# Early-fusion kernel, text stage: the second-layer tile in front of the value matmuls, and the row maximum first on VectorE

### What is the reference?

```python
for i in range(N_LAYER):
    qkv = h @ c_attn_w[i] + c_attn_b[i]
    q, k, v = jnp.split(qkv, 3, axis=-1)
    ...
    w = jnp.einsum('bhqd,bhkd->bhqk', q, k) * scale
    w = w * causal + -10000.0 * (1.0 - causal)
    w = w + ext_mask
    p = jax.nn.softmax(w, axis=-1)
    a = jnp.einsum('bhqk,bhkd->bhqd', p, v)
    a = a.transpose(0, 2, 1, 3).reshape(B, S, D)
    a = a @ c_proj_w[i] + c_proj_b[i]
    n = layernorm(h + a, ln1_w[i], ln1_b[i])
    m = gelu(n @ c_fc_w[i] + c_fc_b[i]) @ mlp_proj_w[i] + mlp_proj_b[i]
    h = layernorm(n + m, ln2_w[i], ln2_b[i])
```

### What was edited?

On TensorE, in items 0, 2, 3 and 4, `down` is issued before `value` and no longer behind it. On VectorE the second norm is split into its sum (which reads bank 7) and the rest; the order in an item becomes maximum, sum, value, shift, rest, where it was value, maximum, shift, sum with rest. Item 6 already had `down` ahead; the other items have no `down`. No instruction is added or removed.

```diff
@@ TensorE
+                    if i in (0, 2, 3, 4) and is_group(t + DOWN_AT[i][0]):
+                        down(t + DOWN_AT[i][0], DOWN_AT[i][1])
                     if is_group(t):
                         value(t, i)
-                    if i in (0, 2, 3, 4) and is_group(t + DOWN_AT[i][0]):
-                        down(t + DOWN_AT[i][0], DOWN_AT[i][1])
                     if i == 0 and is_group(t):
                         queries_keys(t, 1)
@@ VectorE
-            def second_norm(s, j):
-                m, l, k = tile_rows(j), s // GROUPS, (NTL * s + j) % 2
+            def second_sum(s, j):
+                m = tile_rows(j)
                 need(dve, ml_ps, s, j + 1)
                 need(dve, nb_ok, s, j + 1)
                 need(dve, u2_ok, s, j)
                 V.tensor_tensor(r2[0:m, :], bank[7][0:m, 0:D], nb[0:m, j, :], ALU.add).then_inc(r2_ok.sem, 1)
+
+            def second_scale(s, j):
+                m, l, k = tile_rows(j), s // GROUPS, (NTL * s + j) % 2
                 need(dve, r2_ok, s, j + 1)
                 V.bn_stats(st2[0:m, :], r2[0:m, :]).then_inc(st2_ok.sem, 1)
...
                     if i == 6 and is_group(t - 1):
-                        second_norm(t - 1, 1)
+                        second_sum(t - 1, 1)
+                        second_scale(t - 1, 1)
+                    if is_group(t):
+                        maximum(t, i)
+                    if i in (0, 2, 3, 4) and is_group(t + DOWN_AT[i][0]):
+                        second_sum(t + DOWN_AT[i][0], DOWN_AT[i][1])
                     if is_group(t):
                         value(t, i)
-                        maximum(t, i)
                         if i not in POOL_SHIFT:
                             shift(t, i)
                     if i in (0, 2, 3, 4) and is_group(t + DOWN_AT[i][0]):
-                        second_norm(t + DOWN_AT[i][0], DOWN_AT[i][1])
+                        second_scale(t + DOWN_AT[i][0], DOWN_AT[i][1])
```

### Where does the old version spend its time?

How to read it: one execution, slowest core, us unless ns; L and a number is a source line. 1 busy time by engine, 2 the same in 40 slices (tenths; PEclk the granted TensorE clock), 3 DMA queues, 4 the chain that set the end, 5 groups by cost and what they waited for, 6 DMA issues and landing times.

```text
span 2055.0 us, 65576 instructions
## 1 busy us (share of the span) xinstructions
PE 1900.9 (93%) x24910; PEld 1421.2 (69%) x24910; DVE 1516.1 (74%) x3818; ACT 1336.7 (65%) x3004; POOL 1299.6 (63%) x1746
## 2 busy tenths in 40 slices
PE   5899999999999999999999998778999999999976
PEld 3777777777777777777777776545666666666554
DVE  4788888888889888888988885557665656565631
ACT  1387777777777777777777763066666756676641
POOL 5787777777777777777777775435454535444431
PEclk8799999999999999999999999799999999999989
DMA  6000000100010000100000002286555455555500
GB/s 219 12 10 2 2 2 2 53 3 2 2 53 2 2 2 2 53 2 2 3 2 8 10 11 65 81 209 176 147 144 154 126 155 136 144 141 143 137 7 16
DMA packets 100915, 125.61 MB, mean 61 GB/s; under 512 B 8397, under 2 KB 88539, under 8 KB 96209
## 3 DMA queue, kind: packets, MB, share of 16 engines
q1 hardware_dynamic: 99406, 118.96, 21.2%
q0 software_dynamic: 1200, 2.46, 0.4%
HBM read 66.88 MB, written 54.51 MB: 59 GB/s over the span
## 4 chain that ended last, share of the span: by engine, by line
PE 60%; DVE 20%; issue 12%; ACT 2%; POOL 2%; DMA 2%; SPq 1%; DVEq 0%; POOLq 0%; ACTq 0%
PE bank L1015 8%; PE bank L1092 5%; PE bank L1353 4%; DVE rden L1557 4%; PE bank L927 4%; PE bank L1095 3%; DVE rden L1556 3%; PE bank L1256 3%; PE bank L1342 3%; PE bank L974 2%; PE bank L1361 2%; PE bank L1214 2%; PE bank L1288 2%; PE bank L937 2%; DVE mx L1496 2%
## 5 line engine op out<-in xcount | busy, mean ns | idle before, releaser
L555 POOL TENSOR_TENSOR sc<-sc,ext 77x924 f32<-77x924 f32 x160 | 316.8, 1980 | 55.8 <-DVE sc L1491 54.2
L761 ACT ACTIVATE pT<-bank 77x462 f32<-77x462 f32 x320 | 158.8, 545 | 187.4 <-PE bank L937 186.4
L1491 DVE TENSOR_TENSOR sc<-bank,cst 77x924 f32<-77x924 f32 x160 | 178.1, 1113 | 80.1 <-PE bank L927 80.0
L802 ACT ACTIVATE ej<-ej,mn 128x159 f32<-128x159 f32 x480 | 198.1, 417 | 49.1 <-DVE mn L1641 48.9
L1015 PE MATMUL bank<-wc,gel 128*128 128x192 f32 (+1 forms) x1200 | 215.8, 330 | 5.4 <-DVE k_last L1548 3.4
L1015 PEld LDWEIGHTS bank<-wc,gel 128*128 128x128 f32 (+1 forms) x1200 | 196.1, 187 | 14.8 <-issue 10.5
L560 POOL TENSOR_TENSOR sc<-sc,mx 77x924 f32<-77x924 f32 x80 | 139.3, 1741 | 84.7 <-DVE mx L1496 84.7
L1496 DVE TENSOR_REDUCE mx<-sc 77x12 f32<-77x924 f32 x160 | 175.9, 1100 | 0.1
L937 PEld LDWEIGHTS bank<-cst,sc 77*77 77x77 f32 x1920 | 159.4, 151 | 21.7 <-issue 11.5
L937 PE MATMUL bank<-cst,sc 77*77 77x77 f32 x1920 | 163.3, 236 | 9.3 <-DVE sc L1491 9.0
L647 POOL TENSOR_SCALAR rs<-mv 128x1 f32<-128x1 f32 x80 | 24.8, 311 | 230.8 <-DVE mv L1651 230.1
(11 more groups left out here) (188 smaller groups left out, 5279.2 us busy)
## 6 DMA issues: line engine op xcount, KB each, us to landing
pos_scratch<-pos_out SPq DMA_DIRECT2D x128, 285.0 KB, 4.4
pos_in<-pos_scratch SPq DMA_DIRECT2D x32, 954.0 KB, 5.3
pos_scratch<-pos_out SPq DMA_DIRECT2D x128, 71.2 KB, 2.7
pos_in<-pos_scratch SPq DMA_DIRECT2D x32, 238.5 KB, 5.7
row<-in_rows SPq DMA_DIRECT2D x5, 672.0 KB, 5.2
pat<-in_patches SPq DMA_DIRECT2D x21, 153.0 KB
hc<-h_in SPq DMA_DIRECT2D x32, 96.0 KB
out<-yj SPq DMA_DIRECT2D x32, 96.0 KB
```

The costliest lines, as they stand in the source:

```text
L555: nc.gpsimd.tensor_tensor(sc[:, k, :, :], sc[:, k, :, :], e.broadcast_to([TXT, NH, TXT]), ALU.add).then_inc(biased.sem, 1)
L761: nc.scalar.activation(pT[:, 6 * half:6 * half + 6, :].rearrange("p h k -> p (h k)"), bank[half][0:TXT, 0:6 * TXT], ACT.Identity).then_inc ...
L802: nc.scalar.activation(e, e, ACT.Exp, bias=mn[:, p, k:k + 1], scale=-1.0, accum_out=dn[:, p, k:k + 1]).then_inc(ex_ok.sem, 1)
L1491: V.tensor_tensor(dst, src, msk, ALU.mult).then_inc(masked.sem, 1)
```

### What were the times without the change?

| | |
|---|---|
| Time, median of three (lowest to highest) | 2058.27 us (2058.18 to 2060.12) |
| Profiled execution, its own time | 2056.77 us |
| Its span in the profile | 2055.0 us |
| Granted TensorE clock, mean | 0.975 of full speed |
| TensorE matmul busy | 1900.9 us (93%) |
| VectorE busy | 1516.1 us (74%) |
| ScalarE busy | 1336.7 us (65%) |
| GpSimd busy | 1299.6 us (63%) |
| Chain that ended last | TensorE 60%, VectorE 20%, issue 12% |

### What was predicted before the run?

TensorE's order was taken to set the pace in the text stage. 0.72 + 3 x 0.26 = 1.5 us per step, in about 18 of the 20 steps, gives 27 us more: 2083 us, range 2070 to 2093.

### What happened to the run time?

Change in run time: +1.2%.

The changed kernel takes 2087.24 us (median of five runs, 2081.63 to 2088.08), the kernel before 2060.03 us in the same comparison (2058.18 to 2060.49). The ratio is 1.0125, with a 95% interval of 1.011 to 1.0139: 1.25% slower. The profiled execution has a span of 2081.6 us where it was 2055.0, and the granted TensorE clock is as before (0.976 against 0.975 in the mean).

A forecast was written before the change was run, and what follows sets the result against it.

The forecast's parts named there:

- item 4 grows by about 0.7 us: Text stage, item 4: second layer still starts at about 608.28 us, value matmuls come behind it; about 0.7 us more.
- items 0, 2 and 3 grow by 0.26 us each: Second layer waits for the sum behind the projection, values follow; 0.26 us more in item 3, same taken for 0 and 2.
- VectorE's new order meets no wait of TensorE: VectorE, text stage: equal sum of work; earlier maximum and earlier release of bank 7 meet no visible TensorE wait; no cost.
- slack in VectorE's chain: VectorE's part of the text stage's chain: slack may take up some of the 27 us; no size given.
- about 18 of the 20 steps: Text stage: a step grows by 1.5 us in about 18 of the 20 steps, 27 us in all.
- the other side: Bank free when second layer comes: only the wait before values goes, some 11 us, 2047 us; faster by over 0.2%: 0.06.

### Why was the prediction right?

The forecast was 2083 us, 1.2% slower, with a range of 2070 to 2093; the measured time is 2087.24 us, 1.25% slower (1.011 to 1.0139). The main cause is the one it named. The matmuls of the second layer write bank 7, which VectorE is still reading when they come, and the value matmuls, which are free to run at that time, now stand behind them in TensorE's order. TensorE's waits in front of the second layer grew from 1.8 to 15.7 us over 600 us of the text stage, 1.4 us per step of eight items, and a step grew by 1.44 us (60.38 to 61.82). With VectorE's new order kept and TensorE's old order put back, the kernel took 2058.22 us, and 2059.35 before the change: the loss is TensorE's order.

**That item 4 grows by about 0.7 us, because the second layer's start there is set by the copy of the last keys.** Right: the item grew by 0.65 us (8.58 to 9.23), and the idle time before the second layer went from 0.18 to 0.83 us. With item 4 alone put back into the old order the kernel took 2072.3 us and the item 8.58 us. The forecast took 0.72 us for the value matmuls, from their start to the start of the second layer in item 3; with nothing to wait for they take 0.66 (621.88 to 622.54).

**That items 0, 2 and 3 grow by 0.26 us each, because the sum behind the projection ends after the result that the values need.** The mechanism was right, and the total too (0.78 us), but that is luck: two errors cancel.

- The exchange costs more than 0.26 us. Items 2 and 3 grew by 0.37 and 0.35 us. In item 3 the second layer starts 0.14 us after that sum has ended (672.31 to 672.45), where 0.05 was assumed, and the values come 2.00 us behind it, where 1.95 was assumed; they take 0.66 us, and not 0.72.
- Item 0 grew by 0.06 us only, though the exchange is no cheaper there: the second layer starts 3.83 us after the item's start (644.01 to 647.84), and in items 2 and 3 3.82. What differs is VectorE. Before, it was busy with the row maximum of the item before until 1.12 us after the start of item 0, and the result for the values came at 3.72 us; with the maximum first it comes at 3.42. With VectorE's order alone item 0 took 8.00 us where it was 8.29. So VectorE's order takes 0.29 us off this item, and the exchange adds 0.35.

**That VectorE's new order meets no wait of TensorE, and so costs nothing.** Right in the sum, wrong in the parts; this was the weak step. With VectorE's order alone, and TensorE's old one, the kernel took 2058.22 us, against 2059.35 before (ratio 0.9987 to 1.0006), but item 0 was 0.29 us shorter and items 3 and 4 were 0.13 and 0.14 us longer. In the changed kernel the gain in item 0 is there; the start of VectorE's work on the scores of items 3 and 4, which had come late, is back at 0.72 us. The new order on TensorE with the old one on VectorE was not run.

**That some of the 27 us may be taken up by slack in VectorE's chain.** Wrong, though small (2083 was forecast, where 27 us on 2058 give 2085). The items without an exchange kept their lengths (item 1: 7.92 us in both, items 5 to 7: 19.63 and 19.64), so no loss of one item was made up in a later one. In item 1 TensorE does arrive differently, but its MLP matmuls start only when ScalarE has made their input (ready at 658.26 us, start at 658.36, after the change), so the wait in front of them grew (7.7 to 12.1 us in ten steps) with no change in the item.

**That the loss comes in about 18 of the 20 steps, 27 us.** Somewhat too much. The full loss stands in 16 steps, and from the first scores of the text stage to the last it is 23.8 us. The profiled executions differ by 26.6 us, of which 2.2 stand ahead of the first scores and are not shown to come from the change. That the medians differ by 27.2 us is thus in part luck.

**That the other side would be a bank that is free when the second layer comes.** It is not free, and an experiment shows what it would be worth. With the sum behind the projection taken 0.86 us earlier after an item's start, between the two reciprocals of the attention, the changed kernel took 2061.93 us, and items 2 and 3 were 0.19 and 0.42 us shorter than before the change. So the wait in front of the values, which the forecast put at about 0.2 us per item, can be saved; but item 4 took 1.03 us more than before the change (9.61 us), as the last keys still set the start of its second layer and now came 4.93 us after its start and not 4.56. In all this kernel was no faster than the one before (ratio 1.0006 to 1.0025). The same edit on the old order took 2077.29 us, 0.9% slower than before. Which of the two orders is better thus hangs on which bank VectorE gives free first.

The Trainium skill, page "PSUM — Partial Sum Buffer", section "Engine vs sequencer instructions", says that matmuls start and complete in program order; the trace agrees, since in item 4 the value matmuls had their input at 618.56 us and started at 621.88, behind a second layer that waited until 619.86.

What moves the changed kernel's time between its runs (2081.63 to 2088.08) stays open: the steps have one length in the profiled execution, and only that one has a trace.

### What carries over to other kernels?

Before two pieces of work on an in-order engine change places, note for each the moment when its bank or operand comes free; the one that is free first goes first, and fills the wait that the other has anyway. A short piece that is ready and fits into the wait of a long one costs nothing in front of it, and its whole length behind it (0.65 us per item 4 here). If the order is to be changed all the same, move the read that frees the bank in the same edit: here that was worth 25 us with one order, and cost 18 with the other. And if an edit moves work on two engines, work out each part by itself in every item: here 0.29 us given back by one engine hid in a total that looked right.

### What did the runs show of the hardware?

The restart after a wait has no single price. The value matmuls start 0.05 us after VectorE's instruction has ended (in item 5 after the change, that ends at 628.24 and they start at 628.29), the matmuls of the second layer 0.14 to 0.15 us after theirs (672.31 to 672.45, 619.71 to 619.86). Both write a tile of 192 columns; what makes the difference was not tested.

```profile
627.92 0.32 DVE L1563 TENSOR_TENSOR aT<-bank,rden 128x154 f32<-128x154 f32 x1
```

```profile
628.29 0.55 PE L974 MATMUL bank<-wa,hT 128*77 128x192 f32 x2 [0.46 <-DVE aT L1563]
```

VectorE's multiplication in the first norm (L1517) is held up by GpSimd's bias add (L555). Between 500 and 1100 us of the kernel before, all 30 of these multiplications that start while such an add runs end 0.20 to 0.26 us behind its end and take 0.42 to 1.54 us; the other 20 take 0.42 to 0.45. At the end of a step, before, and then with VectorE's order alone changed:

```profile
629.42 1.99 POOL L555 TENSOR_TENSOR sc<-sc,ext 77x924 f32<-77x924 f32 x1
630.08 1.54 DVE L1517 SCALAR_TENSOR_TENSOR u<-r,mv,row 128x192 f32<-128x192 f32 x1
```

```profile
627.72 1.99 POOL L555 TENSOR_TENSOR sc<-sc,ext 77x924 f32<-77x924 f32 x1
629.02 0.90 DVE L1517 SCALAR_TENSOR_TENSOR u<-r,mv,row 128x192 f32<-128x192 f32 x1
```

So an order that moves GpSimd's work also moves what VectorE's instructions cost. What holds the multiplication up was not tested.
